# Input terms of two neighbouring groups made in one GpSimd operation

### Which function is being tuned?

```python
dA  = jnp.exp(dts[..., None] * A[None, None])
dBu = dts[..., None] * Bm[:, :, None, :] * hs_ble[..., None]
def step(state, inp):
    a, bu, c = inp
    state = a * state + bu
    y = jnp.einsum('ben,bn->be', state, c)
    return (state, y)
...
y = (scan_out + hidden * D[None, :, None]) * jax.nn.silu(gate)
```

### What does the change do?

One operation makes the input terms of groups g and g + 1 (four states, 2,048 columns) at the even slots; the odd slots make none. Its waits are for both groups: both spreads of B, and the ring's place of the second group. The count of input terms goes by pairs.

```diff
+PAIR = 2
...
+        def wait_input(eng, ch, e, g):
+            eng.wait_ge(g_dbu, ch.at(ET * NG // PAIR, e * NG // PAIR + g // PAIR + 1))
...
                         if wide is b_bc:
-                            sp.wait_ge(g_dbu, ch.at(ET * NG, g + 1 - NG))
+                            wait_input(sp, ch.prev(), ET - 1, g)
...
                 if e == 0:
-                    pool.wait_ge(s_b[g], ch.at(16, 16))
-
-                pool.wait_ge(t_sum, ch.group(e, g + 1 - RING))
+                    for k in range(g, g + PAIR):
+                        pool.wait_ge(s_b[k], ch.at(16, 16))
+
+                pool.wait_ge(t_sum, ch.group(e, g + PAIR - RING))
                 nc.gpsimd.tensor_tensor(
-                    h_buf[:, g % RING], dtu[:, e % 2, :].unsqueeze(1).to_broadcast((P, GN, CH)),
-                    b_bc[:, g * GN:(g + 1) * GN, :], ALU.mult).then_inc(g_dbu, 1)
+                    h_buf[:, g % RING:g % RING + PAIR].rearrange("p r n t -> p (r n) t"),
+                    dtu[:, e % 2, :].unsqueeze(1).to_broadcast((P, PAIR * GN, CH)),
+                    b_bc[:, g * GN:(g + PAIR) * GN, :], ALU.mult).then_inc(g_dbu, 1)
...
                 for s in range(SLOTS):
                     e, g = divmod(s, NG)
-                    input_term(now, e, g)
+                    if g % PAIR == 0:
+                        input_term(now, e, g)
...
             def scan(ch, e, g):
-                dve.wait_ge(g_dbu, ch.group(e, g + 1))
+                wait_input(dve, ch, e, g)
```

### Where does the old version spend its time?

One profiled execution on the slowest core, in us unless ns is written; L12 is line 12 of the kernel. 1 busy time (PEld: TensorE's weight loads), 2 busy tenths in 40 slices (PEclk: granted clock), 3 DMA queues, 4 the chain that ended last, 5 costly groups with the idle time before them and its releaser, 6 DMA issues. The chain is left out here.

```text
span 3000.3 us, 27384 instructions
## 1 busy us (share of the span) xinstructions
PE 2660.9 (89%) x6576; PEld 1192.3 (40%) x6576; DVE 2174.8 (72%) x2767; ACT 1460.6 (49%) x2543; POOL 2185.0 (73%) x1270
## 2 busy tenths in 40 slices
PE   7578988989997899899789988988769999999998
PEld 3233333333333333333333333333224445765443
DVE  2398888978978897898889889899824551223666
ACT  3346654765665476567557655655422111221433
POOL 0499988989988898999889899999913661001764
PEclk9799999999998999999999999999889999999999
DMA  3422411131131113112211311210035433887542
GB/s 118 159 97 85 183 39 50 39 131 50 46 113 52 46 43 134 39 50 100 68 50 40 137 38 51 92 64 32 7 137 186 149 122 114 268 267 241 176 127 85
DMA packets 130502, 301.76 MB, mean 101 GB/s; under 512 B 22848, under 2 KB 23104, under 8 KB 125856
## 3 DMA queue, kind: packets, MB, share of 16 engines
q1 hardware_dynamic: 96928, 243.61, 24.5%
q0 software_dynamic: 25088, 39.59, 3.8%
q10 hardware_dynamic: 8320, 16.78, 1.5%
HBM read 243.05 MB, written 101.19 MB: 115 GB/s over the span
## 5 line engine op out<-in xcount | busy, mean ns | idle before, releaser
L453 POOL TENSOR_TENSOR h_buf<-dtu,b_bc 128x1024 f32<-128x1024 f32 x512 | 1196.7, 2360 | 13.6 <-POOL dtu L443 7.5
L810 PE MATMUL y_p<-h_buf,ident 128*128 128x512 f32 x2048 | 1007.0, 625 | 98.5 <-POOL h_buf L466 93.9
L635 ACT ACTIVATE a_p<-dts,par 128x512 f32<-128x512 f32 x1024 | 662.9, 681 | 706.9 <-DVE h_buf L967 503.3
L466 POOL TENSOR_TENSOR h_buf<-h_buf,c_bc 128x1024 f32<-128x1024 f32 x256 | 603.6, 2358 | 81.4 <-DVE h_buf L956 71.2
L810 PEld LDWEIGHTS y_p<-h_buf,ident 128*128 128x128 f32 x2048 | 398.8, 200 | 640.0 <-issue 454.2
L956 DVE TENSOR_TENSOR_SCAN a_p<-a_p,state,h_buf 128x512 f32<-128x512 f32 x256 | 314.3, 1273 | 45.1 <-ACT a_p L635 36.9
L956 DVE TENSOR_TENSOR_SCAN h_buf<-a_p,state,h_buf 128x512 f32<-128x512 f32 x256 | 311.7, 1266 | 35.0 <-POOL h_buf L453 13.9
L956 DVE TENSOR_TENSOR_SCAN a_p<-a_p,h_buf 128x512 f32<-128x512 f32 x256 | 299.1, 1214 | 46.8 <-ACT a_p L635 41.6
L967 DVE TENSOR_TENSOR h_buf<-a_p,c_bc 128x1024 f32<-128x1024 f32 x256 | 311.7, 1218 | 3.3
L956 DVE TENSOR_TENSOR_SCAN h_buf<-a_p,h_buf 128x512 f32<-128x512 f32 x256 | 295.9, 1204 | 22.8 <-POOL h_buf L453 15.1
L750 PE MATMUL hid_p<-xnt,wp 128*128 128x512 f32 x512 | 255.5, 626 | 59.2 <-DVE edge L930 33.0
(11 more groups left out here) (166 smaller groups left out, 3044.5 us busy)
## 6 DMA issues: line engine op xcount, KB each, us to landing
b_bc<-bc_scratch SPq DMA_DIRECT2D x64, 512.0 KB, 7.1
c_bc<-bc_scratch SPq DMA_DIRECT2D x64, 512.0 KB, 6.5
we<-in_wexp SPq DMA_DIRECT2D x32, 1024.0 KB, 7.0
wp<-in_wpack SPq DMA_DIRECT2D x66, 256.0 KB, 2.7
wg<-in_wgate SPq DMA_DIRECT2D x64, 256.0 KB, 2.7
xe_scratch<-xft ACTq DMA_DIRECT2D x8, 2048.0 KB, 7.8
xe<-xe_scratch SPq DMA_DIRECT2D x32, 512.0 KB, 3.8
ye_scratch<-yo POOLq DMA_DIRECT2D x32, 512.0 KB, 7.3
```

What stands on the lines that cost most here:

```text
L453: nc.gpsimd.tensor_tensor(h_buf[:, g % RING], dtu[:, e % 2, :].unsqueeze(1).to_broadcast((P, GN, CH)), b_bc[:, g * GN:(g + 1) * GN, :], AL ...
L466: nc.gpsimd.tensor_tensor(h_buf[:, g % RING], h_buf[:, g % RING], c_bc[:, g * GN:(g + 1) * GN, :], ALU.mult).then_inc(g_cp, 1)
L635: nc.scalar.activation(bank_of(g, k), dts[:, e % 2, :], ACT.Exp, scale=a_neg[:, e, n:n + 1]).then_inc(a_exp, 1)
L810: mm = nc.tensor.matmul(y_p[:], ident[:], h_buf[:, g % RING, k, :], start=False, stop=(g == NG - 1 and k == GN - 1))
```

### What were the times without the change?

| what | before |
|---|---|
| median time of three runs | 2999.64 us |
| the profiled execution's own time, and its span | 3001.9 us, 3000.3 us |
| TensorE busy, share of the span | 2660.9 us, 89% |
| VectorE busy | 2174.8 us, 72% |
| ScalarE busy | 1460.6 us, 49% |
| GpSimd busy | 2185.0 us, 73% |
| granted TensorE clock, mean of the span | 0.959 |

### What happened to the run time?

The edit cost 0.93% of the run time.

The changed kernel takes 3026.78 us (median of four runs, 3025.75 to 3027.82) against 2999.22 us before on the same chip: ratio 1.0093, interval 1.0076 to 1.0111, so 27.6 us slower. The profiled execution took 3027.82 us with a span of 3026.2 us.

The account below looks back on a forecast made before the run. No engine was taken to bound all of the state loop; every unit closes a ring of waits. Exposed boundaries 53 us plus TensorE waiting 15 us, less some 40 us given back: 28 us slower, 3,028 us, between 2,985 and 3,070.

Parts of the forecast that it names:

- the ring: State loop, every unit: VectorE's dts releases GpSimd's dtu, dtu the first input term, that term the next unit's first scan.
- A pair takes 4,532 ns, and GpSimd saves 36 us: GpSimd's input products: 4,532 ns against about 4.67 us for two back to back, 0.14 us times 256 pairs.
- At a unit's end the first scan starts some 2 us later: Unit boundary: the term comes near 1,074.9 instead of VectorE starting the scan at 1,072.91 after waiting 0.45 us.
- Three unit starts of eight are exposed, 24 times 2.2 us, 53 us gross: Unit boundaries without convolution or statistics before the scan: three of eight in a chunk lose 2.2 us each, 53 us.
- TensorE loses 15 us to the later C products: C products of groups 0, 2 and 4 move behind one more input; TensorE waits an estimated 15 us.
- Shorter operations and other idle time give back 40 us: Shorter operations and idle time elsewhere may return some 40 us of the loss.
- The rival: GpSimd is saturated, VectorE's lead hides the later handover, 36 us come through nearly whole: 2,967 us; chance of faster 0.2.

### Why was the prediction right, and which terms were not?

The change lost 27.6 us: 2999.2 us before, 3026.8 after. The main cause is that it lengthens the ring in which each unit closes on the next: GpSimd's dtu releases the first input term, that term VectorE's first scan, and the scans come back to GpSimd, through VectorE's dts, which releases the next dtu, and through GpSimd's own C products. The pair hands the first term over 2.2 us later. That alone (groups 0 and 1 in one operation, everything else as before) took 3035.0 us, 38.3 us more than before, and the late handover with GpSimd's operations left single but in the new order cost 18.8 us on top of that order. The later C products are a second cause, which overlaps with the first: that order alone cost 25.7 us, and with only groups 0 and 1 taken apart again the changed kernel still lost half, at 3011.3 us.

Where the ring was given slack, by making dts one slot earlier, the changed kernel took 2957.0 us and the old one, with the same slack, 2965.2: the loss is gone. The slack took 53 us off VectorE's wait for input terms in the changed kernel and about 1 us in the old one.

- *A pair takes 4,532 ns, and GpSimd saves 36 us.* Right: 4,529 ns, and 35.9 us less busy (2185.0 to 2149.1 us). By this case's rows a column costs 2.12 ns and the start about 190 ns. The Trainium skill, "GPSIMD Engine Reference", section "Elementwise — side-by-side cycle accounting", gives a measured 4,497 ns for an addition of two f32 inputs at N = 2,048; this trace's product of that width agrees to within 1%.
- *At a unit's end the first scan starts some 2 us later.* Right: from dtu to the scan it was 4.00 us and is 6.17, and VectorE's wait for that term went from 0.45 to 2.62 us.
- *Three unit starts of eight are exposed, 24 times 2.2 us, 53 us gross.* As a sum of VectorE's waits near the mark, 64 us more, but spread otherwise: VectorE waited at 41 of the 64 unit starts, 2.6 us each in the mean, and had already waited at 32, 1.2 us each, before. As time 53 us was too much: the late first term alone cost 38 us.
- *TensorE loses 15 us to the later C products.* The estimate named no rows. It was mis-sized, and is not a term to be added. The order alone (single operations, both inputs of a pair first) cost 25.7 us. But in the changed kernel TensorE's wait for C products even fell, from 93.9 to 72.2 us, and its wait for VectorE's gated output rose from 123.5 to 173.7 us. That output stands behind the first scans in VectorE's program, so the late first term delays it: with that term alone late the wait was 169.6 us, with the order alone 100.6. Order and handover together, with nothing saved, took 3041.2 us: 44.5 us, where the order alone and the late first term alone add up to 64.
- *Shorter operations and other idle time give back 40 us.* Too much as well: the wide operation, against single ones in the same order with the same handover, returned some 14 to 17 us of the 36 (44.5 us lost without it and 27.6 with it, on two chips).

So the direction and the mechanism of the late first term were right, but that the forecast of 3,028 us came so near to 3026.8 was luck: 68 us of loss less 40 of return was written, about 44 less 17 was measured, and two wrong terms cancelled. What failed is the sum, which added two costs that overlap and then took off a return that was too large.

The rival, that GpSimd is saturated, VectorE's lead hides the late handover and the 36 us come through, fell by those waits. In the middle of a unit too the lead is small: with only groups 3 and 4, and 5 and 6, in pairs, first term and C products as before, 12 us were lost, and VectorE waited 25.2 us before group 3 and 28.8 us before group 5, where it had waited 3.0 and 4.7.

How the later C products can cost more than their own delay is seen in one unit of the kernel with the order alone. TensorE waited 2.91 us for group 0's product, its eight sums then took 6.47 instead of 3.60 us, the projection behind them came late, ScalarE waited 4.81 us for it with its decays queued behind, and VectorE 6.36 us for a decay. Over the whole run TensorE's wait for C products rose from 93.9 to 130.5 us and VectorE's for decays from 78.5 to 117.6. In that unit ScalarE took nothing out of turn; the Trainium skill, "Perfetto Trace Analysis", section "Tensor Engine Instruction (MATMUL, LD_WEIGHTS)", calls ScalarE's, VectorE's and GpSimd's queues strictly first in, first out, and this trace agrees with its 4.81 us.

Left open: how much of the remaining loss with groups 0 and 1 taken apart (3011.3 us) is order and how much the later handover of groups 2 to 7, though TensorE's wait for C products, 126.0 us, points to the order; where the order still costs 11 us when dts is early (2976.5 against 2965.2 us); and by which of its steps the early dts, alone, takes 32 us off the kernel before, where VectorE's wait for decays fell by 44 us and GpSimd's for dts by 43.

### What carries over to other kernels?

Merging two operations of a producer saves a fixed cost (here 0.14 us a pair), but hands the first half over later by most of the length of the second (here 2.2 us). Look first at whether that result closes a ring between engines: the rows to read are not the producer's busy time but the consumer's wait for it at the turn of each unit, and all of the producer's own waits for what the consumer gives back. Here the consumer already waited at half of the unit starts before the change, a sign that a later handover would not be hidden. Loosening the ring first (dts one slot earlier) took the kernel from 2997.8 to 2965.2 us, and the merge after that came to 2957.0, likely a gain.

### What did the hardware show that was not expected?

In one unit TensorE's wait cost twice. In the kernel with single operations in the order of the change, TensorE was busy 1.13 us of the 4 us from 1,880; from 1,884 to 1,888 the granted clock was 0.50, the 1.2 GHz level, and from 1,888 to 1,892 on average 0.74. A wait of 2.91 us was followed by eight products that took 6.47 us, 2.87 us longer than the same eight in the kernel before, whose clock stayed at 1.00, the 2.4 GHz level:

```profile
1866.00:1870.00 4.00, 3.77 (x9) 1.82 (x10) 3.96 (x7) 2.90 (x5) 4.00 (x3) 1.00 0.15 56
1870.00:1874.00 4.00, 4.00 (x10) 1.71 (x9) 3.93 (x5) 0.34 (x1) 3.92 (x4) 1.00 0.02 4
```
